# Graph attention in one kernel: the transposition of the probabilities leaves TensorE for VectorE and moves inside SBUF, and the stages change places

### Which function is being tuned?

```python
# B = 32 graphs, L = D = 512, all float32; adj is int32, mostly 0
Q = x @ Wq; K = x @ Wk; V = x @ Wv
sc = einsum('bld,bmd->blm', Q, K) / sqrt(D)
mask = adj == 0
sc = where(mask, -inf, sc)
sc = where(all(mask, axis=-1), 0.0, sc)      # a row without neighbours
w = softmax(sc, axis=-1)
out = einsum('blm,bmd->bld', w, V)
return layer_norm(x + out @ Wo + bo) * gamma + beta
```

### What does the change do?

The 16 transposes of TensorE and their PSUM use go. Rows of x and adj are renumbered on the host, so that a transposition splits into two parts: VectorE transposes 32x32 blocks within each group of 32 partitions, into a tile `blocks`, and SyncE then issues 16 transfers a graph, each of 32 partitions with 513 words (the last one holds the row sum of the exponentials), from `blocks` to `p_t_lo`. ScalarE and VectorE split the moved rows into high and low in place. `v` has one pair instead of two, the mask is written over `adj_raw`, and scores and P times values always use the first four banks, queries and values the other four. The order on TensorE was scores(b), queries(b+1), transposes(b), values(b+1), P times values(b); it is now scores(b), queries(b+1), P times values(b), values(b+1). On VectorE the moments of a graph now follow its outputs directly. On SyncE the moves of graph b stand behind the store of graph b-1, and adj of the next graph is loaded after them. The last two graphs have an order of their own.

```diff
+Q = 32
+QUADS = P // Q
+RUN = 512 + 1
+RUN_ROOM = 512 + 32
-        v = [split_pair(f"v{k}") for k in range(2)]
-        p_t = split_pair("p_t")
+        v = split_pair("v")
+        p_t = sb("p_t_hi", [P, R, L], F32R), sb("p_t_lo", [P, R, RUN_ROOM], F32R)
-        mask_add = sb("mask_add", [P, R, L])
+        mask_add = adj_raw[:].bitcast(F32)
+        blocks = sb("blocks", [P, QUADS, RUN_ROOM])
+        MOVED = 16 * QUADS
+        near, far = banks[:4], banks[4:]
...
+            def move_blocks(b):
+                sp.wait_ge(blocks_ready, STEPS * b + STEPS)
+                for a in range(QUADS):
+                    for q in range(QUADS):
+                        sp.dma_start(p_t[1][Q * q:Q * q + Q, a, :RUN].bitcast(F32),
+                                     blocks[Q * a:Q * a + Q, q, :RUN]).then_inc(pt_moved[a], 16)
...
             def graph(b, par, ahead=2, behind=True, second=False):
                 if ahead >= 1:
-                    sp.wait_ge(mask_ready, b + 1)
-                    load_adj(b + 1)
                     sp.wait_ge(resid_ready, STEPS * b + STEPS)
...
                 if behind:
                     store(b - 1, 1 - par, first=second)
+                move_blocks(b)
+                if ahead >= 1:
+                    sp.wait_ge(masked, STEPS * b + STEPS)
+                    load_adj(b + 1)
...
# TensorE
             def graph(b, par, first=False):
-                scores(b, par, par, first=first)
-                queries(b + 1, 1 - par, first=first)
-                transposes(b, par)
-                values(b + 1, 1 - par, 1 - par)
-                attend(b, par, par)
+                scores(b, par, near, freed=(q_lo, STEPS) if first else (y_ready, STEPS * b))
+                queries(b + 1, 1 - par, far, freed=(v_lo, STEPS * b + STEPS))
+                attend(b, near)
+                values(b + 1, 1 - par, far, freed=(q_lo, STEPS * b + 2 * STEPS))
...
-            scores(B - 2, 0, 0)
-            queries(B - 1, 1, chunks=early)
-            transposes(B - 2, 0)
-            queries(B - 1, 1, chunks=late)
-            attend(B - 2, 0, 1, freed=q_lo)
-            scores(B - 1, 1, 0, last=True)
-            values(B - 1, 1, 1, free=(y_ready, STEPS * (B - 1)), chunks=early)
-            transposes(B - 1, 0, last=True)
-            values(B - 1, 1, 1, free=(y_ready, STEPS * (B - 1)), chunks=late)
-            attend(B - 1, 1, 1, freed=v_lo)
+            scores(B - 2, 0, near, freed=(y_ready, STEPS * (B - 2)))
+            queries(B - 1, 1, far, freed=(v_lo, STEPS * (B - 1)))
+            attend(B - 2, near)
+            scores(B - 1, 1, far, freed=(q_lo, STEPS * B))
+            values(B - 1, 1, near, freed=(y_ready, STEPS * (B - 1)))
+            attend(B - 1, far, v_just_made=True)
...
# ScalarE
+            def high_pt(b, i):
+                act.wait_ge(pt_moved[i], MOVED * b + MOVED)
+                high(p_t[0][:, i, :], p_t[1][:, i, :L].bitcast(F32), pt_hi)
...
+            def high_q_and_pt(b):
+                high_q(b + 1, far, 0)
+                high_q(b + 1, far, 1)
+                high_pt(b, 0)
+                high_q(b + 1, far, 2)
+                high_pt(b, 1)
+                high_pt(b, 2)
+                high_q(b + 1, far, 3)
+                high_pt(b, 3)
...
+            def graph(b, par, first=False):
+                exponentials(b, par, near, first)
+                high_q_and_pt(b)
                 split_xt(b + 2, par)
+                normalise(b, par)
+                for m in range(R):
+                    high_v(b + 1, far, m)
...
+            exponentials(B - 2, 0, near)
+            high_q_and_pt(B - 2)
+            exponentials(B - 1, 1, far)
             normalise(B - 2, 0)
...
# VectorE
+            def transpose_blocks(b, i):
+                dve.wait_ge(exp_done, STEPS * b + i + 1)
+                dve.transpose(blocks[:, :, :L].rearrange("p q (j n) -> p j q n", n=P)[:, :, :, Q * i:Q * i + Q],
+                              probs[:, i, :].rearrange("p (j q r) -> p j q r", q=QUADS, r=Q)).then_inc(blocks_ready, 1)
...
+            def graph(b, par, first=False, reuse=True):
+                softmax(b, par, near, first)
+                low_q_and_pt(b)
+                outputs(b, par, near, reuse)
+                split_xt(b + 2, par)
+                additive_mask(b + 1)
+                for m in range(R):
+                    low_v(b + 1, far, m)
```

More of the change, by code:

```diff
@@ L36, in graph_attention @@
     x_rows = x.rearrange("b (i p) d -> b p i d", p=P)
-    adj_rows = adj.rearrange("b (i p) m -> b p i m", p=P)
     out_rows = out.rearrange("b (i p) d -> b p i d", p=P)
@@ L65, in graph_attention @@
         bo_bc = sb("bo_bc", [P, D])
-        ident = sb("ident", [P, P])
         neg_max = sb("neg_max", [P, 2, R])
-        row_sum = sb("row_sum", [P, 2, R])
         row_inv = sb("row_inv", [P, 2, R])
@@ L106, in graph_attention @@
         exp_done = sem("exp_done")
-        pt_ps = sem("pt_ps")
+        blocks_ready = sem("blocks_ready")
+        pt_moved = [sem(f"pt_moved{a}") for a in range(QUADS)]
         pt_hi = sem("pt_hi")
@@ L127, in graph_attention @@
         stored = sem("stored")
-        ident_zero = sem("ident_zero")
-        ident_ready = sem("ident_ready")
         const_ready = sem("const_ready")
@@ L134, in graph_attention @@
         w_src = [wqT, wkT, wvT, wo]
[L135 to L142, removed]
+        w_part = [v, x_t[1], p_t, q_t]
+        MOVED = 16 * QUADS
+        near, far = banks[:4], banks[4:]
         block = ctx.enter_context(nc.Block())
@@ L154, in load_adj @@
             def load_adj(b):
-                sp.dma_start(adj_raw[:], adj_rows[b]).then_inc(adj_loaded, 16)
+                sp.dma_start(adj_raw[:], adj[b]).then_inc(adj_loaded, 16)
+            def move_blocks(b):
[4 more added lines that the diff above has]
+                                     blocks[Q * a:Q * a + Q, q, :RUN]).then_inc(pt_moved[a], 16)
             def load_x(b, par):
@@ L222, in cols, with scores @@
                 return slice(P * k, P * k + P)
-            def scores(b, par, half, first=False, last=False):
+            def scores(b, par, half, freed):
                 pe.wait_ge(q_lo, STEPS * b + STEPS)
[L226 to L229, removed]
+                pe.wait_ge(*freed)
                 for i in range(R):
-                    product(half_of(half)[i], q_t, cols(i), x_t[par], s_ps)
@@ L233, in queries @@
-            def queries(b, par, first=False, chunks=range(C)):
+                    product(half[i], q_t, cols(i), x_t[par], s_ps)
+            def queries(b, par, half, freed):
                 pe.wait_ge(xt_lo, STEPS * b + STEPS)
[L235 to L244, removed]
+                pe.wait_ge(*freed)
+                for e in range(C):
+                    product(half[e], m_qk, cols(e), x_t[par], q_ps)
@@ L245, in transposes, with values, attend @@
+            def values(b, par, half, freed):
+                pe.wait_ge(*freed)
+                for m in range(R):
+                    product(half[m], x_t[par], cols(m), m_vo, v_ps)
+            def attend(b, half, v_just_made=False):
+                (p_hi, p_lo), (v_hi_part, v_lo_part) = p_t, v
                 for i in range(R):
-                    if last:
-                        pe.wait_ge(exp_done, STEPS * b + i + 1)
+                    pe.wait_ge(pt_lo, STEPS * b + i + 1)
                     for j in range(R):
-                        done = pe.transpose(half_of(half)[i][:, cols(j)], probs[:, i, cols(j)], ident[:])
@@ L250, in transposes @@
[L250 to L271, removed]
+                        if i == 0 and v_just_made:
@@ L272, in attend @@
                             pe.wait_ge(v_lo, STEPS * b + j + 1)
-                        pe.matmul(bank[:], p_hi[:, i, cols(j)], v_hi_part[:, j, :], start=(j == 0), stop=False)
-                        pe.matmul(bank[:], p_hi[:, i, cols(j)], v_lo_part[:, j, :], start=False, stop=False)
-                        done = pe.matmul(bank[:], p_lo[:, i, cols(j)], v_hi_part[:, j, :], start=False, stop=(j == R - 1))
+                        pe.matmul(half[i][:], p_hi[:, i, cols(j)], v_hi_part[:, j, :], start=(j == 0), stop=False)
@@ L276, in attend @@
+                        pe.matmul(half[i][:], p_hi[:, i, cols(j)], v_lo_part[:, j, :], start=False, stop=False)
+                        done = pe.matmul(half[i][:], p_lo[:, i, cols(j)], v_hi_part[:, j, :], start=False, stop=(j == R - 1))
                     done.then_inc(o_ps, 1)
@@ L283, in _ @@
                     for d in range(C):
-                        bank = half_of(k)[d]
+                        bank = (near, far)[k][d]
                         pe.matmul(bank[:], a_hi[:, c, cols(d)], b_hi[:, c, :], start=(c == 0), stop=False)
@@ L289, in _ @@
                             done.then_inc(m_ps, 1)
[L290 to L295, removed]
-            def graph(b, par, first=False):
-                scores(b, par, par, first=first)
-                queries(b + 1, 1 - par, first=first)
```

(181 more changed lines are left out.)

### What does the profiler show before the change?

One profiled execution on the slowest core, in us unless ns is written; L12 is line 12 of the kernel. 1 busy time (PEld: TensorE's weight loads), 2 busy tenths in 40 slices (PEclk: granted clock), 3 DMA queues, 4 the chain that ended last, 5 costly groups with the idle time before them and its releaser, 6 DMA issues.

```text
span 1494.0 us, 18063 instructions
## 1 busy us (share of the span) xinstructions
PE 1480.3 (99%) x6752; PEld 1225.4 (82%) x6752; DVE 814.9 (55%) x1501; ACT 479.9 (32%) x920; POOL 612.3 (41%) x520
## 2 busy tenths in 40 slices
PE   8999999999999999999999999999999999999998
PEld 6888888888888888888888888888888888888886
DVE  5345554565654555645656545656446555456545
ACT  4223333223332233332233322233322333322323
POOL 1104553335543345533355533455433555334545
PEclk9999999999999999999999999999999999999999
DMA  6222231331322321312322213313223223133111
GB/s 258 73 85 90 80 112 56 112 112 58 111 87 82 112 105 63 112 64 104 112 68 100 104 64 112 112 56 112 76 92 112 80 88 112 56 112 113 57 57 57
DMA packets 58097, 139.43 MB, mean 93 GB/s; under 512 B 2400, under 2 KB 2400, under 8 KB 53984
## 3 DMA queue, kind: packets, MB, share of 16 engines
q1 hardware_dynamic: 58080, 139.21, 26.0%
HBM read 105.64 MB, written 33.55 MB: 93 GB/s over the span
## 4 chain that ended last, share of the span: by engine, by line
PE 99%; DVE 0%; DMA 0%; POOLq 0%; ACT 0%; issue 0%; SPq 0%; POOL 0%
PE bank L218 23%; PE bank L216 23%; PE bank L217 23%; PE bank L273 8%; PE bank L274 8%; PE bank L275 8%; PE bank L249 4%; PE bank L285 1%; PE bank L287 1%; PE bank L286 1%; DMA resid<-in_wkT 0%; DVE y L533 0%; DVE v_lo L412 0%; POOLq L40 0%; DVE y L470 0%; DVE stats L440 0%
## 5 line engine op out<-in xcount | busy, mean ns | idle before, releaser
L555 POOL TENSOR_TENSOR var_eps<-mean_var,eps 128x4 f32<-128x4 f32 x31 | 6.3, 203 | 803.0 <-DVE mean_var L443 803.0
L338 ACT ACTIVATE probs<-bank,neg_max 128x512 f32<-128x512 f32 x128 | 88.3, 690 | 620.7 <-DVE neg_max L435 620.7
L551 POOL TENSOR_TENSOR resid<-resid,bo_bc 128x512 f32<-128x512 f32 x128 | 215.4, 1713 | 35.8 <-DMA resid<-in_x 35.8
L412 DVE TENSOR_TENSOR q_t_lo<-bank,q_t_hi 128x512 fp32r<-128x512 f32 x128 | 85.7, 689 | 254.4 <-ACT q_t_hi L326 254.4
L470 DVE SCALAR_TENSOR_TENSOR y<-bank,row_inv,resid 128x512 f32<-128x512 f32 x128 | 96.0, 750 | 204.9 <-PE bank L275 204.7
L412 DVE TENSOR_TENSOR x_t_lo<-x_t_raw,x_t_hi 128x512 fp32r<-128x512 f32 x128 | 206.8, 1673 | 0.0
L273 PE MATMUL bank<-v_hi,p_t_hi 128*128 128x512 f32 x512 | 202.6, 396 | 0.0
L216 PE MATMUL bank<-m_vo_hi,x_t_hi 128*128 128x512 f32 x512 | 202.1, 395 | 0.0
L274 PE MATMUL bank<-v_lo,p_t_hi 128*128 128x512 f32 x512 | 199.6, 390 | 0.0
L218 PE MATMUL bank<-m_vo_hi,x_t_lo 128*128 128x512 f32 x512 | 199.5, 390 | 0.0
L218 PE MATMUL bank<-x_t_hi,m_qk_lo 128*128 128x512 f32 x512 | 199.4, 389 | 0.0
(11 more groups left out here) (68 smaller groups left out, 2120.8 us busy)
## 6 DMA issues: line engine op xcount, KB each, us to landing
x_t_raw<-in_xT SPq DMA_DIRECT2D x32, 1024.0 KB, 7.3
adj_raw<-in_adj SPq DMA_DIRECT2D x32, 1024.0 KB, 7.4
resid<-in_x SPq DMA_DIRECT2D x32, 1024.0 KB, 5.3
out_y<-y SPq DMA_DIRECT2D x31, 1024.0 KB, 5.1
resid<-in_wqT SPq DMA_DIRECT2D x4, 256.0 KB, 3.8
resid<-in_wkT SPq DMA_DIRECT2D x4, 256.0 KB, 4.2
y<-in_wvT SPq DMA_DIRECT2D x4, 256.0 KB, 5.6
y<-in_wo SPq DMA_DIRECT2D x4, 256.0 KB, 5.9
```

Source lines behind the costliest of these rows:

```text
L412: dve.tensor_tensor(dst, src, high_part.bitcast(F32), ALU.subtract).then_inc(signal, 1)
L551: pool.tensor_tensor(resid[par][:, i, :], resid[par][:, i, :], bo_bc[:], ALU.add).then_inc(resid_ready, 1)
```

### How long did it take before?

| | |
|---|---|
| time, median of 3 runs | 1495.77 us (1495.36 to 1497.74) |
| span of the profiled execution | 1494.0 us |
| TensorE matmul busy | 1480.3 us (99%) |
| VectorE busy | 814.9 us (55%) |
| ScalarE busy | 479.9 us (32%) |
| GpSimd busy | 612.3 us (41%) |
| mean granted TensorE clock | 0.999 |
| TensorE's share of the chain that ended last | 99% |
| HBM traffic over the span | 93 GB/s |

### What was predicted before the run?

The prediction took TensorE, busy 99% of the span, to bound the kernel. It summed 1495.8 - 56 (transposes) + 10 (last graph's wait and clock) = 1450 us, and predicted 1449 us, range 1438 to 1461.

### Faster or slower?

Run time went down by 3.2%.

The kernel after the change takes 1448.58 us (median of 4 runs, 1448.21 to 1448.81) against 1495.57 us (median of 4, 1494.5 to 1497.74) before. The ratio is 0.968, with a 95% interval of 0.9666 to 0.9694: 47 us less. The profiled execution has a span of 1446.6 us against 1494.0.

What follows compares the result with a forecast made beforehand.

Steps and rivals of the forecast that it cites:

- Whatever leaves TensorE's program is gained if nothing new makes it wait.: On TensorE, busy 99% of the span: time of removed work is gained in full unless a new wait appears.
- 56 us for the transposes, 1.75 us a graph.: On TensorE: dropping sixteen transposes gives back about 1.75 us a graph, 56 us over 32 graphs.
- No wait for the moves in the steady state.: Before P times values: first part there after 8 to 10 us, last after 14 to 16; wanted at 10.9 and 19.
- About 8 us of waiting in the last graph, and 2 us of clock.: Graph 31: moves behind graph 30's store start at about 24 us; TensorE idles about 8 us, plus 2 us for lower clock.
- The case against a gain: the sixteen moves of a graph take four times a store's 5.1 us, and the last part comes 5.4 us late in every graph.: Moves of 2 KB pieces on every graph: that lateness over 32 graphs makes about 1610 us; chance of slower 0.05.

### Why was the prediction right, with one reason missing?

The forecast was 1449 us (1438 to 1461), faster with a chance of 0.93; measured were 1448.6 us against 1495.6. The total holds, but two terms, the gain from the transposes and the loss in the last graph, were short by 4.1 and 2.7 us and cancelled in part. That the time lay within 1 us of the forecast is partly luck, and the reason given for the gain was incomplete.

**The main cause.** The gain is TensorE's time for the 16 transposes of each graph, and it can be had only because the split of the probabilities no longer stands behind other work on VectorE. Three measurements show both halves. With the transposes put back, unused, in the new kernel, it took 1503.6 us, 55.0 us more. With 12 of the 16 transposes left out of the old kernel, each split reading the one block that is left four times, and nothing else changed, it took 1498.2 us, a ratio of 1.0001 (0.9978 to 1.0025) to the kernel before: no gain. With the same 12 left out and VectorE splitting the probabilities ahead of the mask and of x, it took 1447.5 us. That reordering alone, with all transposes in place, brought 6.4 us.

**"Whatever leaves TensorE's program is gained if nothing new makes it wait."** This is the step that failed as a reason. An old wait was already there, as VectorE's timeline of the kernel before shows:

```profile
712.67 2.04 DVE L421 TENSOR_SCALAR mask_add<-adj_raw 128x2048 f32<-128x2048 int32 x1
714.62 6.86 DVE L412 TENSOR_TENSOR x_t_lo<-x_t_raw,x_t_hi 128x512 fp32r<-128x512 f32 x4
721.41 2.47 DVE L412 TENSOR_TENSOR p_t_lo<-bank,p_t_hi 128x512 fp32r<-128x512 f32 x4
```

VectorE split the transposed probabilities after the mask (2.0 us) and the split of x (6.9 us), and ended at 723.88, as TensorE arrived (723.94). From the end of the queries to P times values it was 12.71 us with 16 transposes and 12.74 us with 4. The trace of the kernel before shows it in two places that the forecast passed over. TensorE's weight loads waited 29 times for the low part of the probabilities (9.3 us), and the first three steps of P times values are 0.29, 0.33 and 0.24 us in place of 0.227. The chain that ended last gave TensorE 99%, and its matmuls are listed with no wait at this place at all; only its weight loads are. The forecast came out because the change takes away the transposes and that wait together: it hides the splits behind the queries and puts the split of x after the outputs.

**56 us for the transposes, 1.75 us a graph.** The size for one graph held: put back into the new kernel, the transposes cost 1.77 us a graph. But the period fell from 45.49 to 43.62 us, 1.87 us. Two pieces were not in the sum. The old wait, 0.2 us a graph, went too: with VectorE's order alone changed the period was 45.29 us. And P times values became 0.11 us longer, 10.99 us where 48 matmuls elsewhere take 10.88; what makes it so was not tested. In all the term was too small by 4.1 us, as P times values of the last graph could start 60.1 us sooner; 0.5 us of this came from the start of the run (the first P times values or transposes begin 73.8 to 74.7 us in, by the run).

**No wait for the moves in the steady state.** This held. The forecast had the first part ready 8 to 10 us after the scores and the last after 14 to 16; measured were 7.8 and 15.4 us, where TensorE wants them after 10.9 and 19. An issue cost 0.63 us instead of the 0.47 us read off the first loads, and a landing 2.0 us, at the low end of the 2 to 4 us assumed. The Trainium skill ("VectorE: DVE Perf Modes", "The three transpose paths") says that VectorE's transpose stays within blocks of 32x32; the moves between partition groups are what it leaves to do, and here they stay hidden in every graph but the last.

**About 8 us of waiting in the last graph, and 2 us of clock.** This held: SyncE issued the last graph's moves behind the store of graph 30, TensorE idled 8.4 us, and at a granted clock of 0.50 afterwards its matmuls took 1.8 us longer. What was missed is 2.3 us behind the last matmul: VectorE splits all four parts of the probabilities, and takes the row sums that travel with them, before the first output, so with the parts late its outputs came late as well. With the moves of the last graph issued ahead of the store, and nothing else changed, the kernel took 1436.7 us, 11.9 us less. The long wait was gone, and the stretch behind the last matmul fell from 10.1 to 8.6 us, where it had been 7.8 us before the change; so 0.8 us of it is not the store's doing.

**The case against a gain: the sixteen moves of a graph take four times a store's 5.1 us, and the last part comes 5.4 us late in every graph.** It did not come: a move lands 2.0 us after its issue, from the first issue (632.77) to the last part's first split (644.29) it is 11.5 us, most of it the issues themselves, and the parts were there 3 to 4 us early.

### What carries over to other kernels?

Before you count the time of work that leaves a busy engine as a gain, follow the stretch around it on the other engines, and compare the steps from start to start with the usual one: an engine that is 99% busy can stand level with a second one, and then the removal alone brings nothing. Look at the waits of the weight loads as well as those of the matmuls. And when a new transfer joins an engine's fixed order of issues, ask at the last round what stands in front of it: a store of the round before can hold up the work of the present one.

### What did the runs show that was not expected?

**The split of x costs VectorE 1.67 us or 0.68 us, by what GpSimd does.** Groups of VectorE by form (total us, mean ns of one), first of the kernel before, then of the kernel after:

```profile
L412 DVE TENSOR_TENSOR x_t_lo<-x_t_raw,x_t_hi 128x512 fp32r<-128x512 f32 x128 | 206.8, 1673 | 0.0
...
L390 DVE TENSOR_TENSOR x_t_lo<-x_t_raw,x_t_hi 128x512 fp32r<-128x512 f32 x128 | 79.8, 684 | 0.0
```

The instruction is the same. In the kernel before with only VectorE's order changed (the probabilities split first), both durations occur in one run (duration ns, least/median/most):

```profile
L412 DVE TENSOR_TENSOR x_t_lo<-x_t_raw,x_t_hi x128: 676/679/1779, 21.0 to 1399.2; 128x512 fp32r<-128x512 f32 x128
```

There are only the two: the 88 splits of x that overlap none of GpSimd's 128x512 passes took 676 to 686 ns, and the 40 that overlap one took 1768 to 1779 ns. In the kernel before, 116 of 128 lie beside such a pass and take 1769 to 1786 ns, the 12 others 679 to 686 ns. Before, it ran beside GpSimd's passes over y and the residual; after, it stands behind the outputs, where GpSimd has only four small operations (at 610.44 to 614.0 in the graph shown). With all transposes in place and the probabilities split first, the mean was 1021 ns, and with 12 of them left out as well 850 ns. The Trainium skill ("SBUF — State Buffer", "SBUF: two separate sides") says that VectorE's operations with two SBUF inputs and GpSimd's that read SBUF lock a shared pair of ports against each other; the durations agree. GpSimd gained too: its addition of `bo_bc` went from 1713 to 1306 ns. In the old order the slow split kept the probabilities waiting some 4 us longer (6.9 us for four splits, 2.5 us after the change); no run changed this alone.

**The two kernels in which VectorE holds TensorE up in every graph scattered more.** The old kernel with 12 transposes left out, whose TensorE waits 35.1 us on VectorE, took 1491.71 to 1506.62 us in 10 runs. Its mean granted clock was 0.999 in the shortest and 0.994 in the longest. The kernel before took 1494.54 to 1502.98 us beside it. There the three kernels without that wait (the new one with the last moves ahead of the store, the new one with the transposes put back, the old one with 12 left out and the probabilities split first) stayed within 1.6 us, the one with the transposes put back in 10 runs. With the order on VectorE changed and all transposes in place the span of the times was 0.9 us, where the kernel before had 3.2 us beside it. But the mean granted clock alone does not tell the time: in the 10 runs with the transposes put back it lay between 0.994 and 0.997, and their times within 1.6 us. And the kernel before itself scattered by 8.4 us in one comparison and by 3.2 us in the other. Whether the short waits themselves let the clock fall in the long runs stays open: no trace of a long run shows it.
